# The exterior products of the attention projections: GpSimd or VectorE

**Profiler page.** One profiled execution on the slowest core, in us unless ns is written; L12 is line 12 of the kernel. 1 busy time (PEld: TensorE's weight loads), 2 busy tenths in 40 slices (PEclk: granted clock), 3 DMA queues, 4 the chain that ended last, 5 costly groups with the idle time before them and its releaser, 6 DMA issues. The chain is left out here.

```text
span 4898.4 us, 50143 instructions; the slowest of 8 cores (4885.2 to 4898.4 us)
## 1 busy us (share of the span) xinstructions
PE 3363.0 (69%) x14468; PEld 1310.1 (27%) x14468; DVE 1081.0 (22%) x1910; ACT 946.9 (19%) x1940; POOL 439.9 (9%) x1578
## 2 busy tenths in 40 slices
PE   2333332224558678848887398989898998989896
PEld 1111111111111111111111143434343433434342
DVE  1111111112341331141112311211122112211127
ACT  0000000002225345516664010101010110101010
POOL 2223333330000000000000000000000000000000
PEclk7656655555555555555555599999999999999998
DMA  3000001111000000000000515151515142332401
GB/s 63 22 22 22 22 22 44 48 43 28 7 14 1 11 9 1 1 20 1 1 1 5 55 25 48 24 48 24 48 24 48 24 41 31 30 42 24 48 5 65
DMA packets 215025, 129.89 MB, mean 27 GB/s; under 512 B 188640, under 2 KB 188640, under 8 KB 214768
## 3 DMA queue, kind: packets, MB, share of 16 engines
q0 software_dynamic: 200944, 76.35, 14.0%
q1 hardware_dynamic: 13824, 50.34, 3.3%
HBM read 192.51 MB, written 8.39 MB: 41 GB/s over the span
## 5 line engine op out<-in xcount | busy, mean ns | idle before, releaser
L791 PE MATMUL pD<-wd_sb,ht 128*128 128x512 bf16 x2816 | 638.4, 383 | 212.7 <-DVEq L803 204.2
L772 PE MATMUL pU<-xfT,wu_sb 128*128 128x512 bf16 x2816 | 666.6, 380 | 27.5 <-DMA wu_sb<-w_up 27.5
L490 PE MATMUL pAV<-PT,Vs 128*65 128x512 bf16 (+3 forms) x1280 | 624.9, 564 | 86.3 <-DVEq L479 41.3
L469 ACT ACTIVATE PT<-pS 128x512 bf16<-128x512 f32 (+3 forms) x1280 | 612.6, 531 | 365.6 <-PE pS L459 349.8
L762 PE MATMUL pG<-xfT,wg_sb 128*128 128x512 bf16 x2816 | 666.7, 380 | 1.0 <-DVEq L741 1.0
L778 ACT ACTIVATE sG<-pG 128x512 bf16<-128x512 f32 x352 | 210.2, 597 | 1752.8 <-PE pG L762 1752.8
L781 DVE TENSOR_TENSOR ht<-sG,pU 128x512 bf16<-128x512 bf16 x352 | 242.2, 688 | 1000.9 <-PE pU L772 1000.9
L791 PEld LDWEIGHTS pD<-wd_sb,ht 128*128 128x128 bf16 x2816 | 268.7, 98 | 582.4 <-issue 285.5
L289 PE MATMUL pTk<-ident,Lsc 128*6 128x128 bf16 x768 | 28.7, 301 | 574.6 <-POOLq L281 574.6
L772 PEld LDWEIGHTS pU<-xfT,wu_sb 128*128 128x128 bf16 x2816 | 275.8, 98 | 361.2 <-issue 29.9
L762 PEld LDWEIGHTS pG<-xfT,wg_sb 128*128 128x128 bf16 x2816 | 275.8, 98 | 334.3 <-issue 3.1
(11 more groups left out here) (114 smaller groups left out, 1554.6 us busy)
## 6 DMA issues: line engine op xcount, KB each, us to landing
wg_sb<-w_gate POOLq DMA_DIRECT2D x8, 2816.0 KB, 28.8
wu_sb<-w_up POOLq DMA_DIRECT2D x8, 2816.0 KB, 27.7
wd_sb<-w_down POOLq DMA_DIRECT2D x8, 2816.0 KB, 20.8
xa<-x_kv SPq DMA_DIRECT2D x32, 512.0 KB, 4.1
xa<-xq SPq DMA_DIRECT2D x16, 512.0 KB, 3.8
xa<-xq_prev SPq DMA_DIRECT2D x16, 512.0 KB, 3.7
xqr<-xq SPq DMA_DIRECT2D x16, 512.0 KB, 4.1
out_q<-outst SPq DMA_DIRECT2D x16, 512.0 KB, 2.6
```

What stands on the lines that cost most here:

```text
L469: P.emit("scalar", lambda s, sb=sb, off=off, pslot=pslot, ncols=ncols: s.activation(PT[pslot][:, 0:ncols], pS[sb][:, off:512], AF.Exp, bia ...
L490: return te.matmul(pAV[hb][:, off:512], Vs[:, kc, h, :], PT[pslot][:, 0:ncols], start=(kc == 0), stop=(kc == K - 1))
L772: ins = te.matmul(pU[gi][:], wu_sb[:, hc * 8 + dc, :], xfT[:, dc, tc * 512:(tc + 1) * 512], start=(dc == 0), stop=(dc == 7))
L791: ins = te.matmul(pD[:, nb * 512:(nb + 1) * 512], ht_sb[:, hc, t * 128:(t + 1) * 128], wd_sb[:, hc, nb * 512:(nb + 1) * 512], start=(hc == ...
```

**Timings so far.**

- median of 3 runs: 5088.22 us (4899.95 to 5131.09)
- the profiled execution: 4899.95 us
- its span on the slowest core: 4898.4 us (cores: 4885.2 to 4898.4)
- busy in the span: PE, PEld: 3363.0 us (69%), 1310.1 us (27%)
- busy in the span: DVE, ACT, POOL: 1081.0 us (22%), 946.9 us (19%), 439.9 us (9%)

**Reference program.**

```python
_PAIRS = [(0, 1), (0, 2), (0, 3), (1, 2), (1, 3), (2, 3)]
def exterior(p1, p2):
    parts = [p1[..., i] * p2[..., j] - p1[..., j] * p2[..., i] for i, j in _PAIRS]
    L = jnp.stack(parts, axis=-1)
    n = jnp.maximum(jnp.linalg.norm(L, axis=-1, keepdims=True), 1e-12)
    return L / n
...
L_q = exterior(q1, q2)          # (B, T, 16, 6), from x and the row before it
L_k = exterior(k1, k2)          # (B, T, 16, 6)
JL_k = L_k @ _J6.T
attn = jnp.einsum('bqhc,bkhc->bhqk', L_q, JL_k) * scale
...                             # causal softmax, times v = x @ W_v, then W_o
x = _layernorm(x + attention(x))
x = _layernorm(x + moe(x))      # 8 experts, 2 per token
```

**Patch.** All instructions of `ext_front` and `ext_back` that ran on GpSimd run on VectorE. The copy of the 128 columns goes to one buffer in place of two, and the semaphore `kk` between the copy and the products is gone. The squared norm is summed by one `reduce_sum` over the six squares in place of five additions.

```diff
 def ext_front(pv_t, off0, jside, dest, col0):
     ...
-    P.emit("vector", lambda v, lb=lb: v.tensor_copy(kk_sb[lb][:], pv_t[:, off0:off0 + 128]),
-           waits=[("mmv", P.val("mmv")), ("ss", se - 1)])
-    P.emit("vector", lambda v: v.drain(), inc="kk")
+    P.emit("vector", lambda v: v.tensor_copy(kk_sb[:], pv_t[:, off0:off0 + 128]),
+           waits=[("mmv", P.val("mmv"))])
+    P.emit("vector", lambda v: v.drain())
     for c, (i, j) in enumerate(PAIRS):
-        P.emit("gpsimd", ... g.tensor_mul(prodA[:], kk_sb[lb][:, o1 + i: o1 + 64: 4], kk_sb[lb][:, o2 + j: o2 + 64: 4]))
-        P.emit("gpsimd", ... g.tensor_mul(prodB[:], kk_sb[lb][:, o1 + j: o1 + 64: 4], kk_sb[lb][:, o2 + i: o2 + 64: 4]))
-        P.emit("gpsimd", lambda g: g.drain())
-        P.emit("gpsimd", ... g.tensor_tensor(Lraw[lb][:, :, c], prodA[:], prodB[:], ALU.subtract))
-        P.emit("gpsimd", lambda g: g.drain())
+        P.emit("vector", ... v.tensor_mul(prodA[:], kk_sb[:, o1 + i: o1 + 64: 4], kk_sb[:, o2 + j: o2 + 64: 4]))
+        P.emit("vector", ... v.tensor_mul(prodB[:], kk_sb[:, o1 + j: o1 + 64: 4], kk_sb[:, o2 + i: o2 + 64: 4]))
+        P.emit("vector", lambda v: v.drain())
+        P.emit("vector", ... v.tensor_tensor(Lraw[lb][:, :, c], prodA[:], prodB[:], ALU.subtract))
+        P.emit("vector", lambda v: v.drain())
-    P.emit("gpsimd", ... g.tensor_tensor(Lsq[:], Lraw[lb][:], Lraw[lb][:], ALU.mult), waits=[("rr", P.val("rr"))])
-    ... five tensor_add over Lsq[:, :, 0] to Lsq[:, :, 5], a drain after each
-    P.emit("gpsimd", lambda g: g.tensor_scalar_max(ssb[:], prodA[:], 1e-24))
-    P.emit("gpsimd", lambda g: g.drain(), inc="ss")
+    P.emit("vector", ... v.tensor_tensor(Lsq[:], Lraw[lb][:], Lraw[lb][:], ALU.mult), waits=[("rr", P.val("rr"))])
+    P.emit("vector", lambda v: v.drain())
+    P.emit("vector", lambda v: v.reduce_sum(ssb[:], Lsq[:], axis=AX.X))
+    P.emit("vector", lambda v: v.drain())
+    P.emit("vector", lambda v: v.tensor_scalar_max(ssb[:], ssb[:], 1e-24))
+    P.emit("vector", lambda v: v.drain(), inc="ss")
     ...
 def ext_back(se):
     ...
-    P.emit("gpsimd", ... g.tensor_scalar_mul(nrnrm[:], rnrm[lb][:], -1.0), waits=[("rr", se + 1), ("tk", P.val("tk"))])
+    P.emit("vector", ... v.tensor_scalar_mul(nrnrm[:], rnrm[lb][:], -1.0), waits=[("rr", se + 1), ("tk", P.val("tk"))])
     ... drain, then for each of the six c:
-        P.emit("gpsimd", ... g.tensor_tensor(Lsc[:, :, c], Lraw[lb][:, :, c], rnrm[lb][:], ALU.mult))
+        P.emit("vector", ... v.tensor_tensor(Lsc[:, :, c], Lraw[lb][:, :, c], rnrm[lb][:], ALU.mult))
-    P.emit("gpsimd", lambda g: g.drain(), inc="lk")
+    P.emit("vector", lambda v: v.drain(), inc="lk")
     head_transposes(dest, col0)
```

More of the change, by code:

```diff
@@ L157, in build_program @@
                 Lsc = sbA("Lsc", [128, H, C6], BF16)
-                kk_sb0 = sbA("kk_sb0", [128, 128], F32)
-                kk_sb1 = sbA("kk_sb1", [128, 128], F32)
+                kk_sb = sbA("kk_sb", [128, 128], F32)
                 zb = sbA("zb", [128, 128], BF16)
@@ L221, in build_program @@
                 rnrm = [rnrm0, rnrm1]
-                kk_sb = [kk_sb0, kk_sb1]
                 ext_state = {}
@@ L233, in ext_front @@
                     o1, o2 = 0, 64
-                    first = [("kk", P.val("kk"))]
                     for c, (i, j) in enumerate(PAIRS):
[L236 to L240, removed]
-                        P.emit("gpsimd", lambda g: g.drain())
-                        P.emit("gpsimd", lambda g, c=c, lb=lb: g.tensor_tensor(
+                        P.emit("vector", lambda v, i=i, j=j: v.tensor_mul(
+                            prodA[:], kk_sb[:, o1 + i: o1 + 64: 4], kk_sb[:, o2 + j: o2 + 64: 4]))
@@ L243, in ext_front @@
+                        P.emit("vector", lambda v, i=i, j=j: v.tensor_mul(
+                            prodB[:], kk_sb[:, o1 + j: o1 + 64: 4], kk_sb[:, o2 + i: o2 + 64: 4]))
+                        P.emit("vector", lambda v: v.drain())
+                        P.emit("vector", lambda v, c=c, lb=lb: v.tensor_tensor(
                             Lraw[lb][:, :, c], prodA[:], prodB[:], ALU.subtract))
-                        P.emit("gpsimd", lambda g: g.drain())
-                    P.emit("gpsimd", lambda g, lb=lb: g.tensor_tensor(Lsq[:], Lraw[lb][:], Lraw[lb][:], ALU.mult),
+                        P.emit("vector", lambda v: v.drain())
@@ L246, in ext_front @@
+                    P.emit("vector", lambda v, lb=lb: v.tensor_tensor(Lsq[:], Lraw[lb][:], Lraw[lb][:], ALU.mult),
                            waits=[("rr", P.val("rr"))])
[L247 to L257, removed]
-                    P.emit("gpsimd", lambda g: g.tensor_scalar_max(ssb[:], prodA[:], 1e-24))
@@ L268, in ext_back @@
                     jside, dest, col0, lb = ext_state.pop(se)
-                    P.emit("gpsimd", lambda g, lb=lb: g.tensor_scalar_mul(nrnrm[:], rnrm[lb][:], -1.0),
+                    P.emit("vector", lambda v, lb=lb: v.tensor_scalar_mul(nrnrm[:], rnrm[lb][:], -1.0),
                            waits=[("rr", se + 1), ("tk", P.val("tk"))])
-                    P.emit("gpsimd", lambda g: g.drain())
+                    P.emit("vector", lambda v: v.drain())
                     for c in range(C6):
@@ L275, in ext_back @@
                             m = rnrm[lb] if JSIGN[oc] > 0 else nrnrm
-                            P.emit("gpsimd", lambda g, c=c, oc=oc, m=m, lb=lb: g.tensor_tensor(
+                            P.emit("vector", lambda v, c=c, oc=oc, m=m, lb=lb: v.tensor_tensor(
                                 Lsc[:, :, oc], Lraw[lb][:, :, c], m[:], ALU.mult))
                         else:
-                            P.emit("gpsimd", lambda g, c=c, lb=lb: g.tensor_tensor(
+                            P.emit("vector", lambda v, c=c, lb=lb: v.tensor_tensor(
                                 Lsc[:, :, c], Lraw[lb][:, :, c], rnrm[lb][:], ALU.mult))
-                    P.emit("gpsimd", lambda g: g.drain(), inc="lk")
+                    P.emit("vector", lambda v: v.drain(), inc="lk")
                     head_transposes(dest, col0)
```

**Predicted.** The prediction took stage A as one serial chain per tile with GpSimd a link: 10.43 us replaced by 6.5 on VectorE, about 4.1 saved, times 48 about 200 us, from 4898 to 4700 us; range 4625 to 4800.

**Effect.** The changed kernel took 4752.47 us (median of 13 runs, 4674.78 to 4941.31), the kernel before 4977.85 us (median of 14, 4898.86 to 5160.47). The two profiled executions have spans of 4898.4 us before and 4675.1 us after, 223.3 us apart.

The account below looks back on a forecast made before the run.

Parts of the forecast that it names:

- These 10.43 us count in full: Stage A, each of 48 tiles: TensorE and VectorE idle from VectorE's 128-column copy to GpSimd's last scaling, so all 10.43 us count.
- The cost of a small instruction: Stage A on VectorE: a small tensor-tensor takes 0.167 us, and the next begins 0.09 us after its end across a drain.
- base sum of 6.5 us: VectorE's replacement chain per tile: 26 x 0.17 + 2 x 0.26 + 17 x 0.09 us; under 6 where independent instructions overlap.
- The saving per tile: Stage A: about 4.1 us saved a tile, times 48 about 200 us.
- The strongest objection: Stage A on VectorE: every strided instruction takes 0.29 us, the chain 9.7 us, saving 0.8 a tile; time about 4860 us.
- GpSimd overlaps with nothing that the change could lose: Stage A: GpSimd's work is a link of one serial chain in every tile, so moving it loses no overlap.
- The clock term: TensorE in stage A: a lower clock in a shorter tile gives back some tens of microseconds at most.
- Stages B and C: The stages after stage A: the change leaves them untouched.

**Why the prediction was right, and where its terms were off.**

**The main cause** is that the exterior products stood in full on a serial chain, and VectorE gets through that chain in 5.85 to 6.2 us a tile where GpSimd took 10.4 to 10.7 (from the end of the copy of the 128 columns to the end of the last scaling). Summed over the 47 tiles that have this chain, it is 284 us in place of 496, 212 us less; the span fell by 223.3 us. About 70% of the gain belongs to the engine: with the five additions of the norm kept and everything moved to VectorE, the kernel took 4743.4 us, 157 us less than before. The shorter sum gave the other 68 us; left on GpSimd, where it was made of three additions, a shorter sum gave 40.

**"These 10.43 us count in full"** held. Taking 0.7 us a tile out of GpSimd's stretch, with nothing moved, brought the time down by 40 us, where 48 x 0.7 = 34 come from the stretch itself. The reason was not asked for in the prediction, and it is the order: GpSimd's queue held the scaling that TensorE and VectorE wait for behind the products of the next tile. With the two exchanged and all still on GpSimd, the kernel took 4485.5 us. The change did not remove this wait; it put a faster engine into it.

**The cost of a small instruction** was sized well where it depends on the one before, and too high where it does not. The prediction took 0.17 us and 0.09 across a drain. Products and differences took 0.179 to 0.188 us, and dependent ones began 0.26 us apart. The prediction's base sum of 6.5 us counted independent ones one after the other and named their overlap only as something that could bring it under 6; they begin 0.10 us apart (591.72 and 591.82 in the changed kernel's timeline), the six scalings too. There are 11 such overlaps in a tile. The Trainium skill, VectorE: DVE Perf Modes, section The DRAIN you can't avoid, says that a next instruction which is not held starts earlier; the trace agrees, with 0.10 us between starts of instructions that last 0.18.

**The saving per tile** came out at 4.5 us on the mean (212 us over 47 tiles), where 4.1 us and 200 in all were forecast. The prediction's own sum leaves less than it wrote: 10.43 less 6.5 is 3.9 us a tile, some 190 us. The stretch accounts for 12 of the 23 us between forecast and measurement; the rest comes from terms that the prediction had as nothing or with the other sign (below), and that they partly cancel is luck.

**The strongest objection**, that operands with a stride cost 0.29 us each, did not come about: the products read every fourth element and took 0.187 and 0.179 us, no more than the differences (0.188), which read two dense tiles and write every sixth element.

**"GpSimd overlaps with nothing that the change could lose"** was wrong by a little: in the first tile no scaling is due yet, and GpSimd's products ran beside the preparation of the next tile. The first interval from copy to copy grew from 10.2 to 16.8 us.

**The clock term had the wrong sign.** A lower TensorE clock in a shorter tile was to give back some tens of microseconds; the prediction named no row for it. VectorE waits in every key tile for the products by which TensorE forms V. These waits fell from 220.5 to 208.0 us, 12.5 us less:

```profile
L309 DVE TENSOR_TENSOR Vs<-pV,bvb 128x1024 bf16<-128x1024 f32 x32 | 39.3, 1227 | 220.5 <-PE pV L304 220.5
```

Between 100 and 600 us, all of it key tiles, the granted clock was 0.61 before, 0.67 in the changed kernel and 0.59 in the kernel with the five additions on VectorE, means between the levels of 1.2 and 2.4 GHz (0.5 and 1.0). The rows in that order (window in us, busy us of PE, PEld, DVE, ACT and POOL, PEclk, DMA):

```profile
100.00:600.00 500.00, 170.20 (x1004) 81.25 (x1003) 69.91 (x105) 9.08 (x42) 150.70 (x672) 0.61 0.08 23
```

```profile
100.00:600.00 500.00, 198.01 (x1252) 98.37 (x1273) 206.30 (x890) 11.64 (x54) 0.00 (x0) 0.67 0.09 28
```

```profile
100.00:600.00 500.00, 199.51 (x1143) 96.08 (x1162) 204.79 (x911) 10.35 (x48) 0.00 (x0) 0.59 0.08 26
```

In the kernel with the five additions the waits for V were 228.3 us. So 20 of the 68 us of the shorter sum lie in these waits, at the lower clock, and some 47 in the instructions. Why the clock takes one value in the one and another in the other, with tiles of 18.8 and 20.5 us, was not tested.

**The account**: 212 us from the stretch, 12.5 from the waits for V and 3.5 from VectorE's idle time before the copy of the 128 columns (45.0 to 41.5 us), less 6.6 in the first interval and 1.3 by which the first copy starts later, is 220 us. Some 3 us of the 222.7 that were there when stage B began are not accounted for. Stages B and C are unchanged: of the 223.3 us, all but 0.6 were there by then.

**What to carry to other kernels.**

A stretch of an engine that is busy 9% of the time can be worth all its length, if two other engines stand idle until its last instruction; the idle time in front of the instruction that follows says so. Before such work is moved to a faster engine, look at what stands ahead of the awaited instruction in the same queue: here moving it, with the shorter sum, took 224 us off, and putting the awaited scaling ahead of the next tile's products, on the slow engine, took 414. On an engine that everything else also runs through, the same exchange was worth 27 us.

**What the runs showed of the hardware.**

- For 16 elements a row, VectorE's lead over GpSimd is 1.3 in the duration of one instruction (0.244 to 0.187 us), 1.4 between dependent ones (0.37 or 0.38 to 0.26) and 2 between independent ones (0.20 to 0.10 us from start to start; GpSimd's rows in the kernel before stand below). The Trainium skill, GPSIMD Engine Reference, section 4.1 Engine selection, gives GpSimd as about 2 times slower for instructions with two inputs. Only the rate of independent ones agrees with it here.

```profile
702.23 0.24 POOL L236 TENSOR_TENSOR prodA<-kk_sb 128x16 f32<-128x16 f32 x1 [13.60 <-DVEq L232]
702.43 0.24 POOL L239 TENSOR_TENSOR prodB<-kk_sb 128x16 f32<-128x16 f32 x1
702.81 0.23 POOL L242 TENSOR_TENSOR Lraw<-prodA,prodB 128x16 f32<-128x16 f32 x1
```

```profile
L236 POOL TENSOR_TENSOR prodA<-kk_sb 128x16 f32<-128x16 f32 x288 | 70.4, 244 | 646.6 <-DVEq L232 611.7 <-issue 1.4
```

- Some GpSimd instructions were longer while a cast ran on VectorE. In the kernel with only the order exchanged, a product of GpSimd took 0.69 us beside a cast, 44 of them 0.68 on the mean; alone, and beside VectorE's copies of the transposed tile, they take 0.24. Why the cast does this and the copy does not was not tested:

```profile
410.85 0.71 DVE L207 CAST xab<-xa 128x1024 bf16<-128x1024 f32 x1 [0.26 <-issue]
410.97 0.69 POOL L239 TENSOR_TENSOR prodB<-kk_sb 128x16 f32<-128x16 f32 x1
```

- In the changed kernel the V products of neighbouring tiles kept VectorE waiting 6.05 and 7.09 us by turns, with the same instructions in each (bias addition, timeline; the tile periods of 18.1 and 19.4 us alternate with it). The granted clock goes from 0.5 to 1.0 within these products, sooner in the one than in the other: with the shorter wait (products from 565.3 us) it was 0.50 to 567.2 us and 1.00 from 568.4, with the longer (products from 583.3 us) still 0.50 from 584.0 to 588.0:

```profile
570.57 1.23 DVE L297 TENSOR_TENSOR Vs<-pV,bvb 128x1024 bf16<-128x1024 f32 x1 [6.05 <-PE pV L292]
...
589.97 1.23 DVE L297 TENSOR_TENSOR Vs<-pV,bvb 128x1024 bf16<-128x1024 f32 x1 [7.09 <-PE pV L292]
```
